# A decoder layer's expert rows: each unit's weighted sums taken in turn with the next unit's dots

### Which function is being tuned?

```
x = _layernorm(x + attn(x))                 # causal self attention, 16 heads, rope, output projection + bo
x = _layernorm(x + xattn(ctx_1024, x))      # 120 context rows, 16 heads
x = _layernorm(x + ffn(x))

def _L0_ffn_ref(hidden_states, Wq, keys, down_embed, up_embed, Wg, Wu, Wd):
    ...
    sx, ix = jax.lax.top_k(sim[0], TOPK)
    sy, iy = jax.lax.top_k(sim[1], TOPK)
    all_scores = (sx[..., :, None] + sy[..., None, :]).reshape(b, t, HEADS, TOPK * TOPK)
    all_indices = (ix[..., :, None] * NUM_KEYS + iy[..., None, :]).reshape(b, t, HEADS, TOPK * TOPK)
    scores, pk = jax.lax.top_k(all_scores, TOPK)
    indices = jnp.take_along_axis(all_indices, pk, axis=-1)
    down = down_embed[indices]
    up = up_embed[indices]
    w = jnp.einsum('btd,bthkd->bthk', hidden_states, down)
    w = jax.nn.silu(w) * jax.nn.softmax(scores, axis=-1)
    experts_states = jnp.einsum('bthk,bthkd->btd', w, up)
    mlp = jax.nn.silu(hidden_states @ Wg.T) * (hidden_states @ Wu.T) @ Wd.T
    return mlp + experts_states
```

### Which lines change?

A unit's 18 steps now come in the order of the new list `TURN`: the unit's weights, then its sums taken in turn with the 8 dots of the next unit, then the next unit's scores, then the last three sums. The weights of that next unit follow these. The 8 dots and the scores of unit 0 run ahead of chunk 4's steps. So the eighth unit's dots and scores fall into the MLP, and the nine steps at the start of the next batch hold weights, three sums and five dots. The sums of `y3` wait for the sum before by its count only where they need it. ScalarE computes the silus of a chunk's steps ahead of the chunk's gate and no longer behind it. The numbers of steps in `MLP_STEPS` and `PLACES` stay as they are.

```diff
--- before.py
+++ after.py
@@ -61,8 +61,11 @@
 SLOTS = 16
 GATHERS = TT * SEL
 EUNITS = TT * EH
-STEPS = 2 * TOPK + 2
-AHEAD = 2
+
+
+TURN = ([("weights", 0), ("sum", 0), ("dot", 0), ("sum", 1), ("dot", 1), ("dot", 2), ("sum", 2), ("dot", 3), ("dot", 4),
+         ("sum", 3), ("dot", 5), ("dot", 6), ("sum", 4), ("dot", 7), ("scores", 0)] + [("sum", e) for e in (5, 6, 7)])
+STEPS = len(TURN)
 NOW_UNITS = 8
 NOW_STEPS = NOW_UNITS * STEPS
 NOW = NOW_UNITS * TOPK
@@ -86,7 +89,7 @@
 BESIDE_NORM, BESIDE_Q2 = BESIDE_OUT + 1, BESIDE_OUT + 2
 FIRST_CROSS = BESIDE_Q2 + 1
 assert len(PLACES) == FIRST_CROSS + CROSS_UNITS and sum(PLACES) == (EUNITS - NOW_UNITS) * STEPS
-assert PLACES[START] <= TOPK + 1
+assert PLACES[START] <= EH * STEPS
 
 
 SELF_END = SELF_UNITS + 6
@@ -112,7 +115,7 @@
 def rows_left(steps):
 
     unit, s = divmod(steps, STEPS)
-    return unit * TOPK + max(0, s - TOPK - 2) // 2 * 2
+    return unit * TOPK + sum(kind == "sum" for kind, _ in TURN[:s]) // 2 * 2
 
 
 def deferred_rows(place):
@@ -715,8 +718,8 @@
 
             def expert_silus(b, steps):
                 for n in steps:
-                    if n % STEPS == TOPK - AHEAD:
-                        expert_silu(b, n // STEPS)
+                    if TURN[n % STEPS][0] == "scores" and n // STEPS + 1 < EUNITS:
+                        expert_silu(b, n // STEPS + 1)
 
             def take_turned(b, u, rows_, width):
 
@@ -825,6 +828,10 @@
                     act.wait_ge(sim_done, at(b, TT, t + 1))
                     copy(vp[:, t * 1024:(t + 1) * 1024].rearrange("p (j k) -> p j k", j=2), S[t % 2][:, :, :]).then_inc(sim_ready, 1)
                 for k in range(CHUNKS):
+                    if k >= TT:
+                        if k == TT:
+                            expert_silu(b, 0)
+                        expert_silus(b, mlp_steps(k))
                     act.wait_ge(gu_done, at(b, CHUNKS, k + 1))
                     if k >= 2:
                         act.wait_ge(hid_ready, at(b, CHUNKS, k - 1))
@@ -832,14 +839,13 @@
                     if k == TT - 1:
                         act.wait_ge(shifted_ready, at(b, TT, TT))
                         nc.scalar.activation(expo[:, :, :, :], expo[:, :, :, :], ACT.Exp).then_inc(expo_ready, 1)
-                    if k >= TT:
-                        expert_silus(b, mlp_steps(k))
 
             batch(0, True)
             with act.Fori(1, NB) as b:
                 batch(b, False)
             for q in range(NOW_UNITS, EUNITS):
-                expert_silu(NB - 1, q)
+                if q > NOW_UNITS:
+                    expert_silu(NB - 1, q)
                 if q == NOW_UNITS:
                     act.wait_ge(down_done, CHUNKS * NB)
                 if q >= NOW_UNITS + 2:
@@ -853,7 +859,7 @@
 
         @block.vector
         def _(dve):
-            count = [0]
+            count, dots_at, sum_at = [0], [0], [0]
 
             def link(ins):
 
@@ -866,8 +872,9 @@
                 ins.then_inc(dve_chain, 1)
 
             def clear_links():
+                dve.wait_ge(dve_chain, count[0])
                 dve.sem_clear(dve_chain)
-                count[0] = 0
+                count[0], dots_at[0], sum_at[0] = 0, 0, 0
 
             v = nc.vector
             bc = lambda ap, axis, shape: ap.unsqueeze(axis).to_broadcast(shape)
@@ -1007,23 +1014,30 @@
                                               in1=x2[:, t, :], scale=1.0, scalar=0.0, op0=ALU.mult, op1=ALU.add,
                                               accum_out=dots[:, t, e:e + 1])
 
-            def expert_step(b, n, sums_here=True):
-
-                q, s = divmod(n, STEPS)
+            def scores(b, q):
+
                 t, h = divmod(q, EH)
                 part = slice(h * TOPK, (h + 1) * TOPK)
-                if s < TOPK - AHEAD:
-                    ins = dot(b, q, s + AHEAD)
-                    if s == TOPK - AHEAD - 1:
-                        link(ins)
-                elif s == TOPK - AHEAD:
-                    link(v.tensor_tensor(act_in[:, t, part], dots[:, t, part], valid[:, t, part], ALU.mult))
-                    v.tensor_tensor(act_in[:, t, part], act_in[:, t, part], wlast[:, t, part],
-                                    ALU.add).then_inc(act_in_ready, 1)
-                elif s <= TOPK:
-                    if q + 1 < EUNITS:
-                        dot(b, q + 1, s - TOPK + AHEAD - 1)
-                elif s == TOPK + 1:
+                if dots_at[0]:
+                    dve.wait_ge(dve_chain, dots_at[0])
+                link(v.tensor_tensor(act_in[:, t, part], dots[:, t, part], valid[:, t, part], ALU.mult))
+                v.tensor_tensor(act_in[:, t, part], act_in[:, t, part], wlast[:, t, part],
+                                ALU.add).then_inc(act_in_ready, 1)
+
+            def expert_step(b, n, sums_here=True, before_mlp=False):
+
+                q, s = divmod(n, STEPS)
+                kind, e = TURN[s]
+                t, h = divmod(q, EH)
+                part = slice(h * TOPK, (h + 1) * TOPK)
+                if kind == "dot" and q + 1 < EUNITS:
+                    ins = dot(b, q + 1, e)
+                    if e == TOPK - 1:
+                        mark(ins)
+                        dots_at[0] = count[0]
+                elif kind == "scores" and q + 1 < EUNITS:
+                    scores(b, q + 1)
+                elif kind == "weights":
                     dve.wait_ge(silu_ready, at(b, EUNITS, q + 1))
                     if q < NOW_UNITS:
                         link(v.tensor_tensor(gall[:, t, part], act_out[:, t, part], soft[:, t, part], ALU.mult))
@@ -1039,21 +1053,23 @@
                         ins.then_inc(weights_ready, 1)
                         dve.wait_ge(weights_ready, q - NOW_UNITS + 1)
                     mark(v.tensor_tensor(glast[:, t, part], gall[:, t, part], gvalid[:, t, part], ALU.subtract))
-                elif sums_here:
-                    e = s - TOPK - 2
+                elif kind == "sum" and sums_here:
                     g = q * TOPK + e
-                    e += h * TOPK
+                    column = h * TOPK + e
                     base = y3[:, t, :]
-                    if e == 0 and q < NOW_UNITS:
+                    if e == 0 and h == 0 and (q < NOW_UNITS or before_mlp):
                         base = x2[:, t, :]
                         if earlier(b):
                             dve.wait_ge(out_done[t], at(b, 16, 0))
-                    if e % 2 == 0 and e > 0:
+                    if e % 2 == 1:
+                        dve.wait_ge(dve_chain, sum_at[0])
+                    elif g > 0:
                         dve.wait_ge(rows_used, at(b, GATHERS // 2, g // 2))
                     ins = v.scalar_tensor_tensor(out=y3[:, t, :], in0=rowsG[:, g % SLOTS, D:EROW],
-                                                 scalar=gvalid[:, t, e:e + 1], in1=base, op0=ALU.mult, op1=ALU.add)
+                                                 scalar=gvalid[:, t, column:column + 1], in1=base, op0=ALU.mult, op1=ALU.add)
                     if e % 2 == 0:
-                        link(ins)
+                        mark(ins)
+                        sum_at[0] = count[0]
                     else:
                         ins.then_inc(rows_used, 1)
 
@@ -1069,16 +1085,18 @@
                 for t in range(TT):
                     norm_apply(y3[:, t, :], y3[:, t, :], t).then_inc(out_ready, 1)
 
-            def deferred(b, place):
+            def deferred(b, place, sums_here=True):
                 for n in deferred_steps(place):
-                    expert_step(b - 1, n)
-
-            def add_mlp(b):
+                    expert_step(b - 1, n, sums_here=sums_here, before_mlp=(place == START))
+
+            def add_mlp(b, begun_too=0):
 
                 dve.wait_ge(down_done, at(b, CHUNKS, CHUNKS))
-                dve.wait_ge(rows_used, at(b, GATHERS // 2, NOW // 2))
+                dve.wait_ge(rows_used, at(b, GATHERS // 2, (NOW + rows_left(PLACES[START]) * (begun_too > 0)) // 2))
+                if begun_too and sum_at[0]:
+                    dve.wait_ge(dve_chain, sum_at[0])
                 for t in range(TT):
-                    begun = t * EH < NOW_UNITS
+                    begun = t * EH < NOW_UNITS + begun_too
                     if not begun and earlier(b):
                         dve.wait_ge(out_done[t], at(b, 16, 0))
                     v.tensor_tensor(y3[:, t, :], y3[:, t, :] if begun else x2[:, t, :], accs[t],
@@ -1094,7 +1112,7 @@
             def batch(b, first):
                 if not first:
                     deferred(b, START)
-                    add_mlp(b - 1)
+                    add_mlp(b - 1, EH if PLACES[START] > 1 else 0)
                 for i in range(ROTATIONS):
                     rope(b, i)
                     if not first:
@@ -1150,9 +1168,12 @@
                     if k < TT:
                         route(b, k)
                     if k == TT:
-                        for e in range(AHEAD):
-                            dot(b, 0, e)
```

(7 more changed lines are left out.)

### What does the profiler show before the change?

The page is one execution under the profiler, slowest core; times in us unless marked ns, Lnnn a source line. Parts: engine busy times, 40 slices in busy tenths (PEclk is TensorE's granted clock), DMA queues, the critical chain, the costliest instruction groups (busy, mean ns, idle before and its releaser), DMA issues.

```text
span 3558.2 us, 53453 instructions
## 1 busy us (share of the span) xinstructions
PE 3317.6 (93%) x16768; PEld 2036.7 (57%) x16768; DVE 2793.1 (78%) x7337; ACT 1075.4 (30%) x3401; POOL 1334.1 (37%) x1189
## 2 busy tenths in 40 slices
PE   8999989999899989999899998999989999899996
PEld 5774467744676447764477544774447744577442
DVE  2349888798877987789886998869888698886975
ACT  3541045301542016420164102541035410354111
POOL 3005632146322563126521265203643046430565
PEclk9999999999999999999998999999999899999998
DMA  4106732267323663237522475224743157431654
GB/s 148 44 32 198 235 123 93 81 196 233 95 94 115 196 214 93 73 115 228 199 85 74 138 261 174 75 73 157 265 147 99 52 178 253 134 118 37 194 172 122
DMA packets 214577, 499.13 MB, mean 140 GB/s; under 512 B 90001, under 2 KB 91409, under 8 KB 212209
## 3 DMA queue, kind: packets, MB, share of 16 engines
q0 software_dynamic: 150016, 281.21, 26.0%
q1 hardware_dynamic: 64240, 214.08, 16.9%
HBM read 734.14 MB, written 8.39 MB: 209 GB/s over the span
## 4 chain that ended last, share of the span: by engine, by line
PE 58%; DVE 30%; issue 6%; ACT 4%; DMA 1%; POOL 1%; SPq 0%; DVEq 0%; ACTq 0%; POOLq 0%
PE S L607 9%; PE M L377 8%; PE T L596 8%; DVE y L1053 5%; PE M L596 5%; PE O L596 5%; DVE rowsG L1006 5%; PE O L453 4%; PE T L438 3%; PE O L565 3%; DVE top1i L961 3%; PE S L535 3%; PE S L422 2%; PE T L551 2%; DVE top L959 2%
## 5 line engine op out<-in xcount | busy, mean ns | idle before, releaser
L1199 POOL DMA_INDIRECT rowsG<-table_dram,idx x1024 | 1133.9, 1107 | 1407.8 <-DVE y L1053 954.9
L1006 DVE CUSTOM_DVE_ANT_0 rowsG<-rowsG,x 128x512 f32<-128x512 f32 x1024 | 725.3, 750 | 83.2 <-DMA rowsG<-table_dram,idx 47.1
L1053 DVE SCALAR_TENSOR_TENSOR y<-rowsG,gvalid,y 128x512 f32<-128x512 f32 x944 | 726.5, 770 | 24.1
L704 ACT ACTIVATE pT<-T 128x512 f32<-128x512 f32 (+4 forms) x704 | 306.7, 486 | 618.9 <-PE T L438 245.5
L607 PE MATMUL S<-ring,qT 128*128 128x512 f32 x1024 | 462.5, 595 | 12.5 <-DVE qT L1092 11.5
L596 PE MATMUL T<-actT,ring 128*128 128x512 f32 x1024 | 450.8, 593 | 0.0
L607 PEld LDWEIGHTS S<-ring,qT 128*128 128x128 f32 x1024 | 193.0, 190 | 265.1 <-issue 236.4
L596 PEld LDWEIGHTS T<-actT,ring 128*128 128x128 f32 x1024 | 194.2, 190 | 241.7 <-issue 240.8
L735 ACT ACTIVATE vp<-S,nmax 128x512 f32<-128x512 f32 (+3 forms) x512 | 265.9, 530 | 92.2 <-DVE nmax L886 90.9
L886 DVE TENSOR_REDUCE nmax<-S 128x2 f32<-128x256 f32 (+3 forms) x256 | 209.8, 822 | 106.5 <-PE S L426 101.6
L370 PE MATMUL T<-xT,ring 128*128 128x512 f32 x512 | 233.6, 607 | 37.9 <-ACT pT L704 25.8
(11 more groups left out here) (154 smaller groups left out, 4738.0 us busy)
## 6 DMA issues: line engine op xcount, KB each, us to landing
ring<-pieces_dram SPq DMA_DIRECT2D x336, 512.0 KB, 5.0
rowsG<-table_dram,idx POOLq DMA_INDIRECT x1024, 4.7
xT<-x_feat_dram SPq DMA_DIRECT2D x8, 1024.0 KB, 8.2
xres<-x_tok_dram SPq DMA_DIRECT2D x8, 1024.0 KB, 10.9
rinvs<-pT SPq DMA_DIRECT2D x64, 128.0 KB, 3.2
attnT<-pT SPq DMA_DIRECT2D x64, 128.0 KB, 3.0
out_dram<-y POOLq DMA_DIRECT2D x32, 256.0 KB, 3.5
ctxT<-ctx_feat_dram SPq DMA_DIRECT2D x8, 240.0 KB, 11.7
```

The source lines that it names most:

```text
L704: return nc.scalar.activation(dst, src, ACT.Identity, bias=bias, scale=scale)
L1006: return v.tensor_tensor_reduce(out=rowsG[:, g % SLOTS, 0:D], in0=rowsG[:, g % SLOTS, 0:D], in1=x2[:, t, :], scale=1.0, scalar=0.0, op0=AL ...
L1053: ins = v.scalar_tensor_tensor(out=y3[:, t, :], in0=rowsG[:, g % SLOTS, D:EROW], scalar=gvalid[:, t, e:e + 1], in1=base, op0=ALU.mult, op1 ...
L1199: g.indirect_dma_start(out=rowsG[:, n % SLOTS, :], out_offset=None, in_=table, in_offset=bass.IndirectOffsetOnAxis(ap=idx[:, t, e:e + 1], ...
```

### How long did it take before?

| | |
|---|---|
| median of 3 runs | 3558.04 us (3551.68 to 3559.31) |
| the profiled execution | 3559.88 us, span 3558.2 us |
| TensorE (PE) busy | 3317.6 us, 93% of the span |
| VectorE (DVE) busy | 2793.1 us, 78% |
| ScalarE (ACT) busy | 1075.4 us, 30% |
| GpSimd (POOL) busy | 1334.1 us, 37% |
| chain that ended last | PE 58%, DVE 30%, issue 6%, ACT 4% |
| dots (L1006) on DVE | 1024 of 750 ns each, 83.2 us idle ahead of them |
| sums (L1053) on DVE | 944 of 770 ns each, 24.1 us idle ahead of them |
| gathers (L1199) on POOL | 1024 of 1107 ns each |

### What happened to the run time?

New time over old: 1.0235, so slower.

| | before | after |
|---|---|---|
| median | 3558.68 us | 3642.41 us |
| profiled execution, span | 3558.2 us | 3641.6 us |
| ratio, 95% interval | | 1.0235 (1.0208 to 1.0263) |
| PE busy | 3317.6 us | 3347.6 us |
| DVE busy | 2793.1 us | 2737.6 us |

The changed kernel is slower by 83.7 us. VectorE does the same operations in 55 us less busy time; TensorE's busy time grows by 30 us although it runs exactly the same 16768 matmuls.

A forecast was written before the change was run, and what follows sets the result against it. TensorE was taken to bound the MLP, VectorE two stretches of the seven later batches. +37 us (chunk 4), -13 (rotations, entry of cross attention), -2 (cross attention) and -4 (tail) gave +18: 3575 us, range 3552 to 3592.

The forecast's parts named there:

- Chunk 4, length of the wait: MLP, ahead of that chunk's product: five more dots and two more sums on VectorE, 4.2 us and some 0.4 more (an estimate).
- Chunk 4, cost of the wait: MLP: TensorE has no later idle time to make up the delay, so 4.6 us x 8 batches = +37 us.
- Entry of cross attention: Seven later batches, TensorE waiting for the first exponentials: VectorE sets the end, some 1.1 us a batch less, within a joint -13.
- The rotations: Seven later batches, TensorE waiting for kT: VectorE sets the end, some 0.7 us a batch less, within a joint -13.
- What came back elsewhere: Within cross attention: the lighter last unit gives -2 us.
- The tail: After the last batch: weights no longer wait for two dots, but GpSimd gathers almost without a pause; only about -4 us.

### Why the forecast had the direction and missed the size

**The main cause.** The forecast was 3575 us, in a range of 3552 to 3592, with a chance of 0.66 for slower. The direction was right and the size was not. The change makes the kernel 83.7 us slower (3642.4 against 3558.7 us) through two stalls of TensorE that it adds to every batch. The first is at MLP chunk 4 and costs 54 us: with that place alone relieved, 5 steps of VectorE instead of 12 ahead of the chunk's product, the changed kernel took 3583.5 us. The second is at the entry of cross attention and costs 35 us in its own stretch: with one small exponential moved behind the copy that TensorE needs, the changed kernel took 3594.4 us, 48.1 us less. With both edits it took 3538.1 us, 0.58% under the kernel before, so what is left of the change is a gain that the two stalls hid. That it comes from the order of the steps, and not from the earlier silus or the fewer waits between sums, was not shown.

**Chunk 4, length of the wait: right.** The forecast was that five more dots and two more sums ahead of chunk 4's product would make TensorE wait 4.6 us in every batch. It waited 4.53 us in the batch that was read.

**Chunk 4, cost of the wait: mis-sized, 37 us forecast and 54 measured.** The forecast charged the wait at its own length. After it the eight matmuls of the down projection took 6.28 us instead of 3.70, with a granted clock of 0.50 (1.2 GHz) in their first half and 0.63 in their second, where it had been 1.00 (2.4 GHz). That is 2.6 us more on top of the wait, or about 7 us a batch. The kernel before with its old order and merely six more steps ahead of this product showed the same, a wait of 4.75 us, then 6.04 us for the eight matmuls, and +54.6 us in all, so the cause is the load there and not the order, nor the silus that now stand ahead of the gates on ScalarE. The Trainium skill, "TensorE: Matmul & The Clock Gate", section "What's actually happening", says that the gated clock is the default and that activity releases it; by that rule the trace agrees, since the clock was at 0.50 when work resumed and at 1.00 once the eight matmuls were done.

**Entry of cross attention: the step that failed.** The forecast gave this stretch a gain of 1.1 us a batch, because VectorE's sums and dots would pass faster there. The stretch up to VectorE's first maximum became 5.0 us longer, 25.8 against 20.8 us. VectorE itself did gain: in the batch read it was done with its steps 20.0 us into the stretch instead of 20.8. But it then stood 5.42 us idle, where it had not waited before, as TensorE's scores now came last, and they were late because of ScalarE. The forecast had followed VectorE's steps and not ScalarE's queue. In the old order the last scores ahead of cross attention were those of the last unit but one. The new order puts the last unit's scores there, eight steps later. ScalarE waits for them, 20.1 us in the batch read against 15.0 before, and the copy of the fourth normed tile stands behind that wait, so TensorE waited 6.14 us instead of 0.94 and then took 5.57 us for 32 matmuls instead of 3.84. With the exponential behind the copy the stretch fell back to 21.2 us. TensorE's wait for the first exponentials of cross attention, from which the forecast had read its gain, did shrink from 29.1 to 12.3 us in all, but not as a gain: from VectorE's first maximum to TensorE's first matmul on the exponentials it took 4.08 us before and 4.09 after, so it was TensorE that came later. The Trainium skill, "Perfetto Trace Analysis", section "Tensor Engine Instruction (MATMUL, LD_WEIGHTS)", calls ScalarE's queue a strict FIFO; the trace agrees, as the copy started 0.11 us after the exponential that had waited 20.1 us.

**The rotations: forecast at 0.7 us a batch less, measured at 0.8 more.** TensorE's wait for the last rotated keys shrank from 42.4 to 24.4 us in all, but its waits for ScalarE's copies in the same stretch grew from 25.8 to 32.1 and from 22.4 to 30.6 us, so the shrunken wait was no measure of the stretch. What lengthens it was not isolated.

**What came back elsewhere.** The forecast gave cross attention 2 us, because the last unit has no dots left there; it gave 12 us in the changed kernel. Most of that is one batch of seven, which took 59.0 us where the others took 63.7 to 66.6. With the exponential moved, and nothing else, it gave 7 x (66.7 - 62.6) = 29 us, again with two batches at 59 us and the others at 63.6 to 65.1. The amount is thus not explained by the dots that left, and why the batches differ stays open.

**The tail: close.** The forecast was 4 us less, since GpSimd issues gathers there almost without a pause; it became 5.2 us less, and GpSimd still pauses only 0.30 us between most of them. What sets the tail's pace was not tested.

**The sum.** Forecast +18, measured +84: 17 us too little for the first stall, 43 too little for the second's stretch (-8 forecast, +35 measured), 11 for the rotations and 8 for self attention, which the forecast left out, less 10 us of more gain in cross attention. The stretch ahead of the next MLP, the tail and the stretch ahead of the first product make up 4 us less.

### What carries over to other kernels?

When an order of work is changed, write down for each place where another engine waits how much work now stands ahead of it, also in the queue of a third engine that hands data on: an in-order engine that stands in a wait for something small holds back whatever is queued behind it. Price a new wait of TensorE above its length where the granted clock falls within it (here a wait of 4.5 us cost 7, and one of 1.5 us left the matmuls behind it at 3.70 us). If a rearrangement loses time, look at whether single places explain it before dropping it: here two small edits turned 2.35% slower into 0.58% faster.

### What did the runs show of the hardware?

A wait of 1.48 us at chunk 3 left the clock alone, as TensorE's row of the kernel with the old order and six more steps shows: the eight matmuls behind it took 3.70 us.

```profile
1615.26 3.70 PE L607 MATMUL S<-ring,qT 128*128 128x512 f32 x8 [1.48 <-DVE qT L1092]
```

Waits of 4.53 and 4.75 us at chunk 4 were followed by eight matmuls of 6.28 and 6.04 us. Already within those waits the mean granted clock read 0.83 and 0.78, that is, it fell while TensorE stood still.

A weighted sum that alternates with dots lets the next instruction start after 0.67 us (a dot at 1637.93 behind a sum at 1637.26 us in the changed kernel), against 0.78 us between two sums in a row (three took 2.34 us), and VectorE's busy time fell from 2793.1 to 2737.6 us with the same operations. TensorE was busy 92% of the span, and the whole kernel with both edits, which has this saving and the other parts of the change, was only 21.7 us faster than the kernel before.
